# A new order of all engines' work in a step of attention, with the second normalisation moved into the next step

## The edit

SyncE: the four copies of the high parts of q and k go out before the second shift, the two of the low parts behind it. TensorE: the q and k products of batch b+1 come directly after the second scores, ahead of the second half of `mix`; the gate's product stands after the first transposed scores, the v product ahead of the second transposed scores and the output product behind them. ScalarE: `split_chunk` becomes `w_high` and `w_scale`, which are placed apart; the second shift's copy comes after q's and k's high parts. VectorE: the turned operand of q is copied ahead of the first denominators, q's and k's low parts come directly after the second maxima, and `norm` of the second normalisation is done one step later (batch b-2), with its splits on ScalarE and GpSimd. GpSimd: the third chunk's low part is taken in the next step.

```diff
--- before.py
+++ after.py
@@ -329,10 +329,10 @@
                 sp.dma_start(region_w[:, buf * WE:(buf + 1) * WE],
                              wffn[bass.ds(c, 1)].rearrange("a p n -> (a p) n")).then_inc(w_in[buf], 16)
 
-            def stack(which, dst, b, q):
+            def stack(which, dst, b, q, parts=(HI, HI, LO)):
 
                 high_done, low_done, places = ((q_hi, q_st, (0, 2, 1)), (k_hi, k_st, (0, 1, 2)))[which]
-                for place, part in zip(places, (HI, HI, LO)):
+                for place, part in zip(places if parts[0] == HI else places[2:], parts):
                     sp.wait_ge(low_done if part == LO else high_done, b + 1)
                     sp.dma_start(dst[HD * place:HD * (place + 1), :, :].rearrange("p (a m) t -> p a (m t)", m=HG),
                                  qk_st[which][part][:, :, :].rearrange("p m t -> p (m t)"),
@@ -375,16 +375,18 @@
                     sp.wait_ge(yT_done, b + 1)
                     sp.dma_start(y_raw[q], y[bass.ds(b + 2, 1)].rearrange("a p n -> (a p) n"),
                                  ).then_inc(y_in[q], 16)
-                if has(b):
+                if final(b):
                     shift(b, 1, q)
-                if final(b):
                     return
                 if has(b + 1):
                     if begun(b * HG):
                         sp.wait_ge(t_mm, b * HG)
                     sp.sem_inc(stood_alone, 1)
-                    stack(0, q_stack[1 - q], b + 1, 1 - q)
-                    stack(1, k_stack[1 - q], b + 1, 1 - q)
+                    stack(0, q_stack[1 - q], b + 1, 1 - q, (HI, HI))
+                    stack(1, k_stack[1 - q], b + 1, 1 - q, (HI, HI))
+                    shift(b, 1, q)
+                    stack(0, q_stack[1 - q], b + 1, 1 - q, (LO,))
+                    stack(1, k_stack[1 - q], b + 1, 1 - q, (LO,))
                     sp.wait_ge(wlo_done, b * WC + 1)
                     load_chunk(b * WC + 3, 0)
                     sp.wait_ge(wlo_done, b * WC + 2)
@@ -440,15 +442,17 @@
                 act.activation(aw[HI][:, c, :, :].rearrange("p k d -> p (k d)"),
                                region_w[:, c * KT * D:(c + 1) * KT * D], ACT.Copy, scale=WS).then_inc(aw_hi, 1)
 
-            def split_chunk(b, buf):
+            def w_high(b, buf):
                 act.wait_ge(w_in[buf], (b + 1) * 16)
                 raw = region_w[:, buf * WE:(buf + 1) * WE]
+                high = act.activation(w_hl[HI][:, bass.ds((b * WC + buf) * WE, WE)], raw, ACT.Copy, scale=WS)
                 if final(b) and buf > 0:
-                    act.activation(w_hl[HI][:, bass.ds((b * WC + buf) * WE, WE)], raw, ACT.Copy,
-                                   scale=WS).then_inc(whi_done, 1)
-                    return
-                act.activation(w_hl[HI][:, bass.ds((b * WC + buf) * WE, WE)], raw, ACT.Copy, scale=WS)
-                act.activation(raw, raw, ACT.Copy, scale=WS).then_inc(whi_done, 1)
+                    high.then_inc(whi_done, 1)
+
+            def w_scale(b, buf):
+                raw = region_w[:, buf * WE:(buf + 1) * WE]
+                if not (final(b) and buf > 0):
+                    act.activation(raw, raw, ACT.Copy, scale=WS).then_inc(whi_done, 1)
 
             def x_high(n):
                 act.wait_ge(xn_done, n + 1)
@@ -535,32 +539,38 @@
                     v_out(b, q)
                 if has(b + 1):
                     y_high(b + 1, 1 - q, r + q)
-                if has(b):
-                    shift_out(b, 0)
-                    split_chunk(b, 0)
-                if has(b - 1):
+                w_high(b, 0)
+                shift_out(b, 0)
+                if has(b - 2):
+                    x2_high(b - 2)
+                w_scale(b, 0)
+                if final(b):
                     ctx_high(b - 1, 0)
-                if has(b - 2):
                     x2_turn_out(b - 2)
-                if has(b):
-                    split_chunk(b, 1)
-                    shift_out(b, 1)
+                w_high(b, 1)
+                w_scale(b, 1)
                 if has(b + 1):
                     qk_high(0, b + 1)
                 if has(b - 1) and not final(b):
-                    ctx_high(b - 1, 1)
+                    ctx_high(b - 1, 0)
                 if has(b + 1):
                     qk_high(1, b + 1)
-                if has(b):
-                    expo(b, 0)
-                    if final(b):
-                        gate_exp(0)
-                    expo(b, 1)
-                    split_chunk(b, 2)
+                if has(b - 2) and not final(b):
+                    x2_turn_out(b - 2)
+                shift_out(b, 1)
+                expo(b, 0)
+                if final(b):
+                    gate_exp(0)
+                if has(b - 1) and not final(b):
+                    ctx_high(b - 1, 1)
+                if not final(b):
+                    w_high(b, 2)
+                expo(b, 1)
+                if final(b):
+                    w_high(b, 2)
                 if has(b + 2):
                     x_high(b + 2)
-                if has(b - 1) and not final(b):
-                    x2_high(b - 1)
+                w_scale(b, 2)
 
             def gate_exp(part):
 
@@ -685,26 +695,26 @@
             def step(b, q, r):
                 if has(b + 1):
                     y_low(b + 1, 1 - q)
-                if has(b):
-                    w_low(b, 0)
-                if has(b - 1) and not final(b):
+                if final(b):
+                    x2_low(b - 2)
+                if has(b - 1):
+                    w_low(b - 1, 2)
+                if has(b - 2) and not final(b):
+                    x2_low(b - 2)
+                w_low(b, 0)
+                if final(b):
+                    return
+                if has(b - 1):
                     ctx_low(b - 1, 0)
-                if has(b) and not final(b):
-                    add_bo(b)
-                if has(b - 1) and not final(b):
+                w_low(b, 1)
+                add_bo(b)
+                if has(b - 1):
                     ctx_low(b - 1, 1)
-                if has(b) and not final(b):
-                    w_low(b, 1)
                 if has(b + 2):
                     rstd(b + 2, var1, ve1, rs1, rstd1)
-                if has(b - 1) and not final(b):
+                    x_low(b + 2)
+                if has(b - 1):
                     rstd(b - 1, var2, ve2, rs2, rstd2)
-                if has(b + 2):
-                    x_low(b + 2)
-                if has(b - 1) and not final(b):
-                    x2_low(b - 1)
-                if has(b) and not final(b):
-                    w_low(b, 2)
 
             steps(pool, step)
 
@@ -953,34 +963,30 @@
                     shift_turn(b, 0)
                     pe.wait_ge(max_done, b * HG + 1)
                     scores(b, 1, q)
-                if has(b - 2) and has(b):
+                if has(b + 1):
+                    q_mul(b + 1)
+                    k_mul(b + 1)
+                if has(b - 2):
                     r_turn(b - 2)
                 if has(b - 1):
                     mix(b - 1, 1, 1 - q)
-                if has(b - 2) and not has(b):
-                    r_turn(b - 2)
+                if final(b):
+                    r_mul(b - 2)
+                shift_turn(b, 1)
+                pe.wait_ge(max_done, b * HG + 2)
+                pe.wait_ge(shift_in[0], (b + 1) * 16)
+                scores_t(b, 0, q)
+                if has(b - 2) and not final(b):
+                    r_mul(b - 2)
+                if final(b):
+                    tile_ranks(0)
                 if has(b + 1):
-                    q_mul(b + 1)
-                if has(b - 2) and not final(b - 1):
-                    r_mul(b - 2)
-                if has(b):
-                    shift_turn(b, 1)
-                if has(b + 1):
-                    k_mul(b + 1)
-                if has(b):
-                    pe.wait_ge(max_done, b * HG + 2)
-                    pe.wait_ge(shift_in[0], (b + 1) * 16)
-                    scores_t(b, 0, q)
+                    v_mul(b + 1)
+                pe.wait_ge(shift_in[1], (b + 1) * 16)
+                pe.wait_ge(exp_done, b * HG + 1)
+                scores_t(b, 1, q)
                 if has(b - 1) and not final(b):
                     o_mul(b - 1)
-                if final(b):
-                    tile_ranks(0)
-                if has(b):
-                    pe.wait_ge(shift_in[1], (b + 1) * 16)
-                    pe.wait_ge(exp_done, b * HG + 1)
-                    scores_t(b, 1, q)
-                if has(b + 1):
-                    v_mul(b + 1)
 
             steps(pe, step)
 
@@ -1469,46 +1475,39 @@
                 dve.tensor_scalar(idx_g[:, cols], idx_f[:, cols], float(N - 1), None, ALU.min).then_inc(idx_done, 1)
 
             def step(b, q, r):
-                if has(b):
-                    maxima(b, 0)
+                maxima(b, 0)
+                if has(b - 2):
```

(25 more changed lines are left out.)

## The program it belongs to

```python
def _attention(x, y):                       # T = 256 tokens, 8 heads of 32
    q, k, v = _heads(x @ Wq.T + bq), _heads(y @ Wk.T + bk), _heads(y @ Wv.T + bv)
    logits = jnp.einsum('bhqd,bhkd->bhqk', q, k) * HD ** -0.5 + causal
    ctx = jnp.einsum('bhqk,bhkd->bhqd', jax.nn.softmax(logits, axis=-1), v)
    return merge(ctx) @ Wo.T + bo

def _moe(x):                                # 8 experts, F = 512, top 2
    topv, topi = jax.lax.top_k(x @ Wg.T, 2)
    comb = one_hot(topi) * softmax(topv)
    h = jax.nn.silu(x @ W1.T + b1) * (x @ W2.T + b2)        # of each expert
    return sum(comb * (h @ W3.T + b3))

x = x + jnp.tanh(g_xattn[0]) * _attention(_layernorm(x), ctx_1024)
x = x + jnp.tanh(g_ffn[0]) * _moe(_layernorm(x))
```

## The kernel as it stood

| | us |
|---|---|
| time, median of 3 runs (lowest, highest) | 381.26 (379.63, 383.39) |
| time of the profiled execution | 382.78 |
| its span | 381.0 |
| PE, DVE, ACT, POOL busy in the span | 316.5, 268.4, 203.2, 212.4 |
| first scores of step 0 / of step 7 | 22.30 / 145.67 |
| first gather of the experts' rows | 169.44 |

### Profiler output for the unedited kernel

How to read it: one execution, slowest core, us unless ns; L and a number is a source line. 1 busy time by engine, 2 the same in 40 slices (tenths; PEclk the granted TensorE clock), 3 DMA queues, 4 the chain that set the end, 5 groups by cost and what they waited for, 6 DMA issues and landing times.

```text
span 381.0 us, 8626 instructions
## 1 busy us (share of the span) xinstructions
PE 316.5 (83%) x2898; PEld 220.4 (58%) x2898; DVE 268.4 (70%) x597; ACT 203.2 (53%) x334; POOL 212.4 (56%) x174
## 2 busy tenths in 40 slices
PE   0767788797979797647999999999999999999930
PEld 0545566675757575433566666766666666666620
DVE  3575588797979685898976989876666666666430
ACT  3337678887978686603455654444444444444320
POOL 6136578696968774313455556555555566655331
PEclk9969899999999898865999999999999999999995
DMA  7866376749484556892134324233333223233200
GB/s 246 268 196 116 128 161 234 171 165 223 142 194 158 175 146 167 293 337 65 56 86 85 56 34 64 49 58 60 59 59 60 53 48 58 46 56 52 36 6 0
DMA packets 29257, 44.40 MB, mean 117 GB/s; under 512 B 6592, under 2 KB 23104, under 8 KB 28832
## 3 DMA queue, kind: packets, MB, share of 16 engines
q1 hardware_dynamic: 21728, 34.38, 31.0%
q0 software_dynamic: 7488, 9.48, 15.6%
HBM read 29.06 MB, written 9.37 MB: 101 GB/s over the span
## 4 chain that ended last, share of the span: by engine, by line
DMA 41%; PE 21%; issue 11%; ACT 9%; SPq 8%; DVE 7%; POOL 1%; POOLq 1%; DVEq 0%; ACTq 0%
DMA out<-y_out,scatter_rows 17%; DMA out<-xn,scatter_rows 14%; PE ps L789 10%; DMA region_a<-region_q 8%; SPq L337 6%; PE ps L873 4%; ACT ffn_w_hi L450 3%; PE ps L839 2%; ACT region_w L451 2%; PE ps L837 2%; DMA constants<-in_consts 2%; ACT x2T L508 1%; PE ps L798 1%; SPq L351 1%; DMA region_x<-token_rows,gather_rows 1%
## 5 line engine op out<-in xcount | busy, mean ns | idle before, releaser
L789 PE MATMUL ps<-ffn_w_hi,xn 128*128 x312 | 100.8, 385 | 0.3 <-ACT xn L587 0.3
L744 POOL DMA_INDIRECT out<-y_out,scatter_rows x24 | 37.9, 1581 | 39.7 <-DMA out<-y_out,scatter_rows 15.8
L789 PE MATMUL ps<-ffn_w_lo,xn 128*128 x156 | 60.0, 385 | 0.0
L734 POOL DMA_INDIRECT region_x<-token_rows,gather_rows x39 | 41.7, 1070 | 32.1 <-DVE region_w L1538 11.1
L789 PE MATMUL ps<-ffn_w_hi,region_w 128*128 x312 | 57.5, 273 | 2.0 <-DVE region_w L1551 1.5
L652 POOL TENSOR_TENSOR ffn_w_lo<-region_w,ffn_w_hi 128x1024 f16<-128x1024 f32 x22 | 46.9, 2133 | 10.2 <-ACT region_w L451 10.2
L789 PEld LDWEIGHTS ps<-ffn_w_hi,xn 128*128 128x128 f16 x312 | 30.9, 99 | 34.2 <-issue 2.5
L1538 DVE SCALAR_TENSOR_TENSOR region_w<-ps,region_a 128x512 f32<-128x512 f32 x78 | 50.3, 686 | 0.0
L581 ACT ACTIVATE region_w<-ps 128x512 f16<-128x512 f32 x39 | 23.3, 596 | 48.6 <-PE ps L1035 48.5
L789 PE MATMUL ps<-ffn_w_lo,region_w 128*128 x156 | 42.5, 273 | 0.0
L1534 DVE COPY slot_gate<-region_x 128x1 f32 x39 | 6.0, 154 | 47.5 <-PE ps L789 47.0
(11 more groups left out here) (182 smaller groups left out, 724.3 us busy)
## 6 DMA issues: line engine op xcount, KB each, us to landing
region_w<-in_wffn SPq DMA_DIRECT2D x24, 512.0 KB, 4.6
region_a<-region_q SPq DMA_DIRECT2D x48, 128.0 KB, 3.4
region_a<-in_bffn SPq DMA_DIRECT2D x2, 1920.0 KB, 7.9
region_a<-in_y SPq DMA_DIRECT2D x8, 256.0 KB, 4.0
out<-region_x SPq DMA_DIRECT2D x8, 256.0 KB, 5.2
token_rows<-x2h SPq DMA_DIRECT2D x8, 256.0 KB
region_x<-in_x SPq DMA_DIRECT2D x1, 1792.0 KB, 10.8
region_a<-in_bffn SPq DMA_DIRECT2D x1, 1280.0 KB, 7.0
```

The source lines that it names most:

```text
L734: pool.indirect_dma_start(xg[q], None, table, bass.IndirectOffsetOnAxis(ap=idx_g[:, i:i + 1], axis=0),).then_inc(xg_in[q], 16)
L744: pool.indirect_dma_start(out_flat[0:known, :], bass.IndirectOffsetOnAxis(ap=idx_s[:, i:i + 1], axis=0), yo[place(i)], None, bounds_check= ...
L789: mm = pe.matmul(dst, left(a, k), right(c, k), start=(n == 0), stop=(n == 3 * kts - 1))
```

## Forecast, written ahead of the run

The prediction took the attention steps as a loop of waits ended by the last stack copy: period 16.7 us, 0.5 us less in six to seven steps (about 3.5), 0.5 back in the last, so 3 less: 378.2 us, range 373.5 to 383.

## Measured

Change in run time: +6.4%.

The kernel with the new order takes 405.81 us (median of 4 runs, 404.82 to 409.59) against 382.32 us for the kernel before in the same comparison. The ratio is 1.064, with a 95% interval of 1.0544 to 1.0736: slower by 23.5 us, where 378.2 us was forecast. Now and then an execution of the same kernel is some 2% slower than its others; the ratios leave such executions out, the medians count them.

The account below looks back on a forecast made before the run.

Parts of the forecast that it names:

- The step is a loop of waits, and the last of the six copies sets it: Attention steps: a step lasts 17.18 us, no engine busy over 14.71; the sixth stack copy lands 1.6 us after the last exponential.
- q's operand and product come a good microsecond sooner, q's high part 0.7 us and the last copy's issue 0.9 us: Attention steps: operand copy no longer behind the reciprocal; ScalarE's weight splits limit high parts to about 0.7 us sooner.
- The shift leaves up to 2 us later, some 11 us into a step: Second shift, after four copies: leaves some 11 us into a step, before 9.1; second transposed scores, output product, residual end later.
- Strongest way to the other side: Shift behind four copies lands late, last exponential and residual end each step: 0.6 us more in seven, 1 in last, 386.5 us.
- Half a microsecond back in the last step, no gain in the first step: Last step: batch 5's normalisation ahead of the routing costs 0.5 us; first step, at a lower clock, gains nothing.

## Review

### Why the prediction was wrong

**The main cause.** The second shift, a 2 KB transfer of maxima, was put behind four copies of 128 KB in SyncE's list, and the whole step turned into a loop through its landing. Putting it there in the kernel before, with the two copies of the low parts behind it and no other engine's list changed, made the kernel 1.0463 times as long (1.0307 to 1.0619); with its transpose late on TensorE and its copy late on ScalarE as well, the kernel before took 396.81 us and not 381.76. Moving the shift ahead of two of the four copies in the changed kernel, which took 405.81 us, and its transpose and ScalarE copy forward with it, gave 12.3 us back (393.53).

**The second cause.** The second normalisation, moved ahead of the copy of q's operand, ran beside GpSimd's split of the weights and took 2.53 us instead of 0.73. Letting GpSimd do that split later gave nothing alone (406.93 us): the late shift still set the step, the later split held up a load of weights on SyncE's list and with it the copies, and TensorE's longest wait for the shift, 5.4 us, was followed by a granted clock of 0.50 (126.50 to 130.30). Once the shift was early, it gave 8.1 us (393.53 to 385.45). Against the 381.76 us of the kernel before, 3.7 us stay open. The two shares, 12.3 and 8.1 us, hold for mending in this order.

Step by step, as the prediction put it:

- *The step is a loop of waits, and the last of the six copies sets it.* Right for the kernel before. What failed is the next step, the belief that it would go on setting it: TensorE's wait for the copies, 15.7 us in all, gave way to one of 17.2 us for the shift.
- *q's operand and product come a good microsecond sooner, q's high part 0.7 us and the last copy's issue 0.9 us.* Wrong in the changed kernel: the copy of q's operand still waited on VectorE, now behind the normalisation, to which the prediction gave no time in a step. q's product started 1.68 us after TensorE had become free, 6.6 us into the step (first scores 125.73, product 132.36) where it had been 6.9 us (57.89, 64.74). The idle stretch was followed by a granted clock of 0.56, and q's and k's products took 4.46 us together. The high part came 9.4 us into the step (before 9.0), and the last two copies went out 14.2 us into it (139.97), where the last one had gone out after 13.2 us. With GpSimd's split behind the normalisation, the products did start directly behind the second scores, and took 2.79 us at a granted clock of 1.00 (135.49 to 138.28).
- *The shift leaves up to 2 us later, some 11 us into a step.* The mis-sized term, and the one that decided. It left about 13.5 us into the step (first scores 125.73, issue 139.24), 4.4 us later than before, since its transpose had been put behind the mix, its copy behind another of 1.02 us on ScalarE, and its issue behind four copies. In five of the seven steps it left right behind the copies; in two, this one among them, its rows came after them (copies issued by 138.92, rows ready at 139.22). The second transposed scores, which need it, so began 17.0 us into the step (142.69) where in the kernel before they had begun after 12.8 us (57.89 to 70.69). Its flight had no term in the sum: 2.7 to 5.8 us from issue to landing in the seven steps.
- *Strongest way to the other side: the exponential and the residual late, 0.6 us more a step.* The mechanism was the right one and its price too low by a factor of five: a step grew by 3 us in the mean (17.7 to 20.8). The prediction took the delay once. But the residual, the statistics, the maxima and the shift of the next step all follow from it, so what stands between two landings in that chain adds to the period.
- *Half a microsecond back in the last step, no gain in the first step.* From the last step's first maxima to the start of the routing it is 8.79 us (168.99 to 177.78) where it was 6.42 (148.03 to 154.45): 2.4 us lost, not 0.5. The first step is where the fault can be read by itself: it has no second normalisation, and yet its second transposed scores sat idle for 3.13 us until the shift had landed.

The trace of the kernel before showed no landing of a shift, because nothing waited for it there, but it bounded it: the second transposed scores began 3.4 to 3.7 us after its issue in all seven steps. For an issue at 66.97 us:

```profile
70.69 0.38 PE L848 MATMUL ps<-mask_t,identb 128*128 128x512 bf16 x1 [0.28 <-ACT region_a L486]
```

It had landed by then. The trace also showed that SyncE issued the copies back to back, one every 0.65 us: four of them ahead of the shift are 2.6 us, to be added to a path that already ended only 1.6 us ahead of the copies' landing.

### What to carry to other kernels

When transfers share a queue, order them by how soon their landing is needed and not by when their data is ready; a small one on the path goes ahead of large ones with slack, and before it is moved, the issue of each neighbour ahead of it (0.65 us here) and its own flight (2.7 to 5.8 us here) are both to be counted. A wait that hides behind another costs nothing until that one is taken away: of two faults in one loop, mending the smaller one alone showed no gain here, and 8.1 us after the larger one was mended. When an order is changed, draw the new loop from the landing to the same landing one step on, and sum it; do not correct the old one by differences.

### What the hardware showed that was not expected

A normalisation instruction of VectorE, 408 ns in the median, took up to 2,216 ns beside a GpSimd subtraction of 2.23 us, and the pair ended just after it; GpSimd lost only 0.1 us (2.23 against 2.13). With the two kept apart, no normalisation instruction took more than 491 ns, and the pair 0.73 us. The Trainium skill ("SBUF — State Buffer", Who interferes with whom) says that VectorE's second pair of ports is GpSimd's only one, that a `tensor_scalar` whose operands meet certain conditions can use it, and that whichever starts first keeps it for its whole instruction while the other blocks. By that rule the second instruction of the pair would end after the split, and the trace agrees in the order: 131.70 after 131.55. The 0.15 us between them are less than the 0.41 us of an instruction alone, so the trace does not show that it stood still to the very end of the split.

A shift of 2 KB took between 2.7 and 5.8 us from issue to landing when it was issued behind four copies of 128 KB. The Trainium skill ("DMA: Bandwidth & Descriptors", Queues, rings and completion order) says that the increment of a transfer's semaphore lands only after all earlier writes of the same DMA engine, which would make a short transfer as slow as the long ones ahead of it. No run here shows it: behind two copies the shift took 2.9 to 5.0 us in the five steps that waited for it, and in the kernel before, where it went out ahead of all six, at most 3.4 to 3.7 us.
